# Macaron FFN on eight cores: the second layer computed on pairs of tiles with seven block products, and its quantization on ScalarE

**Profile.** One profiled execution on the slowest core, in us unless ns is written; L12 is line 12 of the kernel. 1 busy time (PEld: TensorE's weight loads), 2 busy tenths in 40 slices (PEclk: granted clock), 3 DMA queues, 4 the chain that ended last, 5 costly groups with the idle time before them and its releaser, 6 DMA issues.

```text
span 4533.1 us, 65576 instructions; the slowest of 8 cores (4519.9 to 4533.1 us)
## 1 busy us (share of the span) xinstructions
PE 4232.1 (93%) x20556; PEld 2025.0 (45%) x20615; DVE 3215.6 (71%) x4686; ACT 1804.0 (40%) x2022; POOL 1068.0 (24%) x1414
## 2 busy tenths in 40 slices
PE   3469999999999999997999977999999999999999
PEld 2434444444444444443555543444444444444444
DVE  5757777666677776765999976777666677776764
ACT  3333333333333333334889863333333333333332
POOL 0022222222222222221111102222222222222221
PEclk8679999999999999998999988999999999999999
DMA  7635433333434333333555544333333433333333
GB/s 250 197 76 107 101 85 84 84 84 84 90 92 89 84 87 84 84 73 109 157 171 174 170 150 118 86 85 84 84 84 84 91 91 89 84 87 84 84 84 70
DMA packets 775590, 471.04 MB, mean 104 GB/s; under 512 B 687032, under 2 KB 687184, under 8 KB 774480
## 3 DMA queue, kind: packets, MB, share of 16 engines
q1 hardware_dynamic: 774672, 462.66, 41.5%
q10 hardware_dynamic: 576, 4.19, 0.3%
HBM read 194.10 MB, written 104.86 MB: 66 GB/s over the span
## 4 chain that ended last, share of the span: by engine, by line
PE 82%; DVE 4%; issue 4%; ACT 2%; DMA 2%; DVEq 0%; SPq 0%; ACTq 0%
PE f_po L720 39%; PE f_pm L705 39%; PE g_pg L999 4%; DVE g_br L862 1%; DVE g_xr L886 1%; PE g_ti L987 1%; DVE g_xg L844 0%; DVE g_bnb L832 0%; DVE g_br L869 0%; DMA f_xb<-xs 0%; ACT g_sq L944 0%; PE g_to L1011 0%; DVE g_bnb L833 0%; ACT g_ar L932 0%; ACT L922 0%
## 5 line engine op out<-in xcount | busy, mean ns | idle before, releaser
L705 PE MATMUL f_pm<-w1T,f_q1T 128*128 128x512 fp8e4 x8192 | 1797.2, 380 | 73.1 <-DMA f_q1T<-f_q 72.2
L605 ACT ACTIVATE f_h<-f_h 128x1024 f32<-128x1024 f32 x512 | 539.0, 1053 | 2241.5 <-DVE f_h L518 2241.5
L705 PEld LDWEIGHTS f_pm<-w1T,f_q1T 128*128 128x128 f16 x8192 | 802.2, 98 | 1047.5 <-issue 86.1
L720 PE MATMUL f_po<-w2T_b,f_q2T 128*128 128x512 fp8e4 x4096 | 897.3, 380 | 6.1 <-DMA f_q2T<-f_q 6.1
L720 PE MATMUL f_po<-w2T_a,f_q2T 128*128 128x512 fp8e4 x4096 | 896.4, 380 | 6.1 <-DMA f_q2T<-f_q 6.1
L518 DVE SCALAR_TENSOR_TENSOR f_h<-f_pm,f_col,f_b1c 128x1024 f32<-128x1024 f32 x512 | 654.3, 1278 | 317.2 <-PE f_pm L705 317.2
L648 POOL TENSOR_TENSOR f_xb<-f_xb,f_b2c 128x1024 f32<-128x1024 f32 x128 | 301.9, 2358 | 1462.3 <-DVE f_xc L488 1462.3
L525 DVE TENSOR_REDUCE f_col<-f_h 128x1 f32<-128x1024 f32 x512 | 622.2, 1215 | 17.1 <-issue 0.6
L720 PEld LDWEIGHTS f_po<-w2T_b,f_q2T 128*128 128x128 f16 x4096 | 402.1, 98 | 491.0 <-issue 10.3
L720 PEld LDWEIGHTS f_po<-w2T_a,f_q2T 128*128 128x128 f16 x4096 | 401.4, 98 | 490.8 <-issue 9.0
L560 DVE SCALAR_TENSOR_TENSOR f_xb<-f_po,f_col,f_xb 128x1024 f32<-128x1024 f32 x128 | 164.3, 1284 | 631.9 <-PE f_po L720 631.9
(11 more groups left out here) (85 smaller groups left out, 3016.0 us busy)
## 6 DMA issues: line engine op xcount, KB each, us to landing
p_ring<-L_ffn_w SPq DMA_DIRECT2D x80, 512.0 KB, 6.4
f_xb<-L_attn_x SPq DMA_DIRECT2D x64, 512.0 KB, 4.7
xs<-f_xb SPq DMA_DIRECT2D x64, 512.0 KB, 3.1
g_xg<-xs SPq DMA_DIRECT2D x64, 512.0 KB, 5.2
g_xr<-xs SPq DMA_DIRECT2D x128, 256.0 KB, 4.3
xs<-g_xr SPq DMA_DIRECT2D x128, 256.0 KB, 5.5
f_xb<-xs SPq DMA_DIRECT2D x64, 512.0 KB, 4.6
y<-f_xb SPq DMA_DIRECT2D x64, 512.0 KB, 3.1
```

Source lines behind the costliest of these rows:

```text
L605: s.activation(hg[:, sl], hg[:, sl], AF.Gelu).then_inc(s_gelu, 1)
L705: a = t.matmul(pm[i][:, hf * 512:(hf + 1) * 512], q1T[J % 2][:, k * 128:(k + 1) * 128], w1T[:, o:o + 512], start=(k == 0), stop=(k == 7))
L720: a = t.matmul(po[:, n * 512:(n + 1) * 512], q2T[:, fc * 128:(fc + 1) * 128], w2T[:, fc * D + n * 512:fc * D + (n + 1) * 512], start=(fc = ...
```

**Timings so far.**

| | before |
|---|---|
| time, median of 3 runs | 4699.39 us (4531.24 to 4743.57) |
| profiled execution, its own time | 4534.65 us |
| its span, slowest core (all cores) | 4533.1 us (4519.9 to 4533.1) |
| mean granted TensorE clock of the cores | 0.971 to 0.975 |
| TensorE matmul busy | 4232.1 us, 93% |
| VectorE busy | 3215.6 us, 71% |
| ScalarE busy | 1804.0 us, 40% |
| GpSimd busy | 1068.0 us, 24% |
| DMA queue of the loads, stores and transposes | 462.66 MB, 41.5% of 16 engines |

**Task.**

```
def bitlinear(x, w, b):
    xq = act_quant(rmsnorm(x))      # round(x * 127 / max|x|) per token
    wq = weight_quant(w)            # round(w / mean|w|), clipped to -1..1
    return einsum('bsd,fd->bsf', xq, wq) + b

ffn(x) = bitlinear(gelu(bitlinear(x, w1, b1)), w2, b2)

x = x + 0.5 * ffn(layernorm(x))
x = x + recurrence(layernorm(x))    # gates by Wa and Wx (1024 x 1024), then a scan over tokens
x = x + 0.5 * ffn(layernorm(x))
```

**Modification.** Tiles go in pairs. The pair's quantized activations form two rows of halves (`a11`, `a12` from the even tile, `a21`, `a22` from the odd one) and `w2` four blocks, two halves of the features by two halves of the outputs. Layer two of a pair becomes seven products of 16 matmuls each in place of eight, on sums of the halves (`as1` to `as4`, four VectorE additions in f16 a pair) and on sums of the blocks (`T1`, `T2`, `T3`, `N4`, made once in the weight phase by VectorE and GpSimd). Products are added in PSUM or in `xb`: each is evicted by itself, 512 columns wide, and only three of the seven clear their PSUM bank first. The first pass of `quant2` moves from VectorE to ScalarE; `q2` becomes a single buffer; `xb` has 6 buffers for 5. The order of the work on TensorE, VectorE and the DMA queue is that of a pair. `waT` and `wxT` are stored to DRAM in the weight phase and loaded at the start of the recurrence (4 MB, not shown in the diff), and `w2T` grows from 4 MB to 7 MB in SBUF and DRAM.

```diff
-NX = 5
+NX = 6
+NCOL = 6
+B11, B12, B21, B22, T1, T2, N4 = range(7)
+T3 = B12
...
+    w2s = nc.dram_tensor("w2s", [128, 7 * 2048], F32, kind="Internal").ap()
+    gws = nc.dram_tensor("gws", [2, 128, 8 * D], BF16, kind="Internal").ap()
...
+                            if g == 0:
+                                v.wait_ge(s_tevS, 48)
+                                v.wait_ge(s_tevV, 16)
+                            p = g % 4
+                            if g < 4:
+                                v.tensor_tensor(w2_part(T1, p), w2_part(B12, p), w2_part(B11, p),
+                                                op=ALU.subtract, saturate=False).then_inc(s_wT1, 1)
+                            elif g < 8:
+                                v.wait_ge(s_wT1, p + 1)
+                                v.tensor_tensor(w2_part(T2, p), w2_part(B22, p), w2_part(T1, p),
+                                                op=ALU.subtract, saturate=False).then_inc(s_wT2, 1)
+                            elif g < 12:
+                                v.wait_ge(s_wT2, p + 1)
+                                v.tensor_tensor(w2_part(N4, p), w2_part(B21, p), w2_part(T2, p),
+                                                op=ALU.subtract, saturate=False)
...
+                    def _(g):
+                        for p in range(4):
+                            g.wait_ge(s_wT1, p + 1)
+                            g.tensor_tensor(w2_part(B12, p), w2_part(B22, p), w2_part(B12, p),
+                                            op=ALU.subtract, saturate=False)
...
-                q2 = [psb(f"_q2{i}", [128, F], F16) for i in range(2)]
-                q2T = psb("_q2T", [128, F], F16)
+                q2 = psb("_q2", [128, F], F16)
+                a11 = psb("_a11", [128, 2048], F16)
+                a12 = psb("_a12", [128, 2048], F16)
+                a21 = psb("_a21", [128, 2048], F16)
+                a22 = psb("_a22", [128, 2048], F16)
+                as1 = psb("_as1", [128, 2048], F16)
+                as2 = psb("_as2", [128, 2048], F16)
+                as4 = psb("_as4", [128, 2048], F16)
+                as3 = a21
                 bnb = psb("_bnb", [128, 12])
-                cols = [psb(f"_col{i}", [128, 32]) for i in range(3)]
+                cols = [psb(f"_col{i}", [128, 32]) for i in range(NCOL)]
                 pm = [ph.enter_context(nc.psum_tensor(f"{name}_pm{i}", [128, 1024], F32))
                       for i in range(2)]
-                po = ph.enter_context(nc.psum_tensor(f"{name}_po", [128, 1024], F32))
+                po = [ph.enter_context(nc.psum_tensor(f"{name}_po{i}", [128, 512], F32))
+                      for i in range(3)]
+                NP = NT // 2
+                PRODS = ((a11, B11, 0, 0, 0), (a12, B21, 1, 0, 0), (as2, T2, 0, 0, 1),
+                         (as1, T1, 2, 1, 1), (as3, T3, 0, 1, 1), (as4, B22, 2, 0, 1),
+                         (a22, N4, 0, 1, 0))
...
                         def q2_transpose(j, g):
                             J = J0 + j
+                            I = J // 2
+                            dst = ((a11, a12), (a21, a22))[J % 2][g // 2]
                             q.wait_ge(s_q2o, 4 * J + g + 1)
+                            if I >= 1:
+                                if J % 2 == 0:
+                                    q.wait_ge(s_pr, 7 * (I - 1) + 1 + g // 2)
+                                    q.wait_ge(s_sum, 4 * (I - 1) + 3 + g // 2)
+                                else:
+                                    q.wait_ge(s_pr, 7 * (I - 1) + 5 + 2 * (g // 2))
+                            o = (g % 2) * 1024
                             q.dma_start_transpose(
+                                dst[:, o:o + 1024].rearrange("p (k t) -> p k t", k=8),
+                                q2[:, g * 1024:(g + 1) * 1024]
                             ).then_inc(s_q2T[g], 16)
...
+                        def center2(j):
+                            J = J0 + j
                             for p in range(4):
                                 sl = slice(p * 1024, (p + 1) * 1024)
                                 v.wait_ge(s_q2, 4 * J + p + 1)
+                                v.tensor_single_scalar(q2[:, sl], q2[:, sl], 1536.0,
                                                        op=ALU.subtract).then_inc(s_q2o, 1)
 
+                        def sum_s1(i):
+                            I = J0 // 2 + i
+                            for g in range(4):
+                                wait_q2T(v, 2 * I + 1, g)
+                            if I >= 1:
+                                v.wait_ge(s_pr, 7 * (I - 1) + 4)
+                            v.tensor_tensor(as1[:], a21[:], a22[:], op=ALU.add).then_inc(s_sum, 1)
+
+                        def sum_s2(i):
+                            I = J0 // 2 + i
+                            wait_q2T(v, 2 * I, 0)
+                            wait_q2T(v, 2 * I, 1)
+                            if I >= 1:
+                                v.wait_ge(s_pr, 7 * (I - 1) + 3)
+                            v.wait_ge(s_sum, 4 * I + 1)
+                            v.tensor_tensor(as2[:], as1[:], a11[:],
+                                            op=ALU.subtract).then_inc(s_sum, 1)
+
+                        def sum_s3(i):
+                            v.tensor_tensor(as3[:], a11[:], a21[:],
+                                            op=ALU.subtract).then_inc(s_sum, 1)
+
+                        def sum_s4(i):
+                            I = J0 // 2 + i
+                            wait_q2T(v, 2 * I, 2)
+                            wait_q2T(v, 2 * I, 3)
+                            if I >= 1:
+                                v.wait_ge(s_pr, 7 * (I - 1) + 6)
+                            v.wait_ge(s_sum, 4 * I + 2)
+                            v.tensor_tensor(as4[:], a12[:], as2[:],
+                                            op=ALU.subtract).then_inc(s_sum, 1)
+
+                        def outp(i, n):
+                            I = J0 // 2 + i
+                            _, _, bank, m, hf = PRODS[n]
+                            J = 2 * I + m
+                            x = xb[J % NX][:, hf * 512:(hf + 1) * 512]
+                            v.wait_ge(s_pr, 7 * I + n + 1)
                             v.wait_ge(s_c2, 5 * J + 5)
                             v.wait_ge(s_xb2, J + 1)
+                            if n == 1:
+                                v.wait_ge(s_out, 7 * I + 1)
+                            if n == 4:
+                                v.wait_ge(s_out, 7 * I + 4)
+                            if n == 5:
+                                v.wait_ge(s_out, 7 * I + 3)
+                            v.scalar_tensor_tensor(x, po[bank][:], col(2 * i + m, C2), x,
                                                    op0=ALU.mult, op1=ALU.add).then_inc(s_out, 1)
...
+                            nxt = i + 1 < NP
+                            a, b, c = 2 * i, 2 * i + 1, 2 * i + 2
+                            if cur:
+                                evict1(a, 0)
+                                stats(b)
+                                evict1(a, 1)
+                                gmax(a, 0)
+                                quant1(b)
+                                evict1(a, 2)
+                                gmax(a, 1)
+                                center1(b)
+                            if pre:
+                                sum_s1(i - 1)
+                            if cur:
+                                evict1(a, 3)
+                                gmax(a, 2)
+                            if pre:
+                                sum_s2(i - 1)
+                                outp(i - 1, 0)
+                            if cur:
+                                gmax(a, 3)
+                                scale2(a)
+                            if pre:
+                                outp(i - 1, 1)
+                                sum_s3(i - 1)
+                                sum_s4(i - 1)
+                            if cur:
+                                center2(a)
+                            if pre:
+                                outp(i - 1, 2)
+                            if cur:
+                                evict1(b, 0)
+                                if nxt:
+                                    stats(c)
+                                evict1(b, 1)
+                                gmax(b, 0)
+                                if nxt:
+                                    quant1(c)
+                                evict1(b, 2)
+                                gmax(b, 1)
+                                if nxt:
+                                    center1(c)
+                                evict1(b, 3)
+                                gmax(b, 2)
+                            if pre:
+                                outp(i - 1, 3)
+                            if cur:
+                                gmax(b, 3)
+                                scale2(b)
```

(146 more changed lines are left out.)

112 lines of the change are left out of this document (33 added, 79 removed).

**Outcome.** The edit saved 3.6% of the run time.

The changed kernel takes 4366.66 us (median of 4 runs, 4363.97 to 4505.08), beside 4615.32 us for the kernel before (4528.45 to 4743.57). Both sets hold disturbed runs, and undisturbed against undisturbed the ratio is 0.9638, 95% interval 0.961 to 0.9666. On 4530 us that is 164 us less. The forecast was 4390 us, 4325 to 4540.

The account below looks back on a forecast made before the run. TensorE was taken to bound both FFN stages. From 4534 us: -221 (matmuls) +20 (weight phase) +8 (reload) +40 (fill and drain) +10 (steady pair) = 4391 us; predicted 4390 us, range 4325 to 4540 us.

Parts of the forecast that it names:

- 1,024 fewer matmuls: Layer two of both FFN stages: seven products for eight take 1,024 matmuls of 0.2156 us from TensorE, 221 us.
- VectorE with room: FFN stages: VectorE, after its losses and gains of work, comes to 21.2 us of 25.9 us a tile.
- f16 sums of halves: FFN pairs: four added VectorE sums of 2048 a pair, at most 2.7 us each, estimated at 1.8 us.
- ScalarE's pass: FFN tiles: the first quantizing pass, four a tile, moves to ScalarE at about 1.05 us each.
- Filling and draining by pairs: Both ends of each FFN stage: nothing covers the first quantizations and last sums, 20 us a stage.
- The steady pair: FFN: VectorE before the odd tile's first eviction is tightest, about 1 us of slack; 10 us over 64 pairs.
- the forecast's way to slower: FFN: single h and q2 buffers make TensorE wait 5 us a pair, clock falling: 4711 us; slower 0.06.
- The weight phase: Before the first FFN: twelve fp8 block sums end the phase, partly under the loads, costing 20 us.
- upper bound of 33 us: Weight phase: the most the twelve fp8 block sums could cost, by the f32 row.
- The reload of the recurrence's weights: Start of the recurrence: loading its weights again costs 8 us on the path.
- The terms outside the FFN stages: Weight-phase sums, 20 us, and reloading the recurrence's weights, 8 us: 28 us of added cost.
- those inside: FFN stages: fill and drain, 40 us, and the steady pair, 10 us: 50 us of added cost.

**Why the prediction was right, and where its terms were not.**

**The main cause.** The kernel became 3.6% faster because TensorE, busy all the time in both FFN stages, has 1,024 fewer matmuls of 128x512 to do, at 215.6 ns each. The forecast took 221 us for them; the stages shortened by 110.8 and 110.4 us. With the eighth product put back, and all else as changed, the kernel took 4590.96 us, 224 us more, and its first FFN 1786.4 us, as the 1786.0 us of the kernel before. The Trainium skill (TensorE: Matmul & The Clock Gate, Back-to-back issue gap) has about 131 ns a matmul of 512 columns in a stream of weight loads and matmuls, and about 216 ns for an isolated one, by N / 2.4 + 2.5. This kernel is such a stream and ran at 215.6 ns, so for it the measurement decides against the 131 ns.

**Moving the quantization to ScalarE is no source of gain, but in this order of work it keeps the gain whole.** In the kernel before, the move alone changed nothing: ratio 0.9993 (0.9965 to 1.002). In the changed kernel, the pass put back on VectorE behind the scale cost 34 us, as one product of each pair then waits for a PSUM bank; another place in VectorE's order was not tried. The forecast had VectorE with room (21.2 us of 25.9 us a tile; 310.9 us of 400 us, so 20.1 us, was measured). The f16 sums of halves were sized at 1.8 us and took 1.22 us; ScalarE's pass was sized at 1.05 us and took 1.14 us. The Trainium skill (VectorE: DVE Perf Modes, The perf-mode tier table) has a bf16 tensor_tensor of 2048 elements in SBUF at 1224 ns, and the trace's 1212 to 1219 ns in f16, also 16 bits wide, agree.

**Filling and draining by pairs: 40 us forecast (20 us a stage, with no figure of a trace behind it), none measured.** This was the largest miss. At the start of the first FFN TensorE does three tiles of layer one before the first product, where it did two: one more wait of 3.9 us, and the 64 matmuls behind it took 16.64 us in place of 13.98 us, with the granted clock at 0.61 from 352.9 to 360 us. The forecast counted that kind of cost and took the drain to grow as well. The drain shrank. In the kernel before, the last tile's matmuls waited 6.1 us for a transpose and then ran 16.78 us for 13.98 us, with the granted clock at 0.50 (1.2 GHz) for the first 3.3 us; in the changed one the last pair's products wait 1.1 us and run at a granted clock of 1.00, as four products of the pair before lie between layer one and them. Against the kernel before, the start of the first FFN lost 6.1 us more and the end gave 6.4 us back. That the two cancel was luck and no part of the forecast. The timelines of TensorE at the end, the kernel before first, then the one after:

```profile
4491.63 13.98 PE L720 MATMUL f_po<-w2T_b,f_q2T 128*128 128x512 fp8e4 x64
4511.69 16.78 PE L720 MATMUL f_po<-w2T_b,f_q2T 128*128 128x512 fp8e4 x64 [6.08 <-DMA f_q2T<-f_q]
```

```profile
4327.43 3.62 PE L880 MATMUL f_po<-w2T_b,f_a 128*128 128x512 fp8e4 x16
4332.19 7.07 PE L880 MATMUL f_po<-w2T_b,f_a 128*128 128x512 fp8e4 x32 [1.14 <-DVE f_xb L658]
4339.18 7.07 PE L880 MATMUL f_po<-w2T_b,f_as 128*128 128x512 fp8e4 x32
```

**The steady pair: 10 us forecast, none measured.** The tight place was put at the odd tile's first eviction. TensorE waits nowhere in the steady pair, at a granted clock of 1.00, so the forecast's way to slower (5 us of waiting a pair, 4711 us) did not come about either. When VectorE was given the 2.74 us of quantization a tile back, the wait came elsewhere, at the seventh product, for the PSUM bank of the fifth.

**The weight phase: 20 us forecast, 33.3 us measured.** The forecast took the sums to hide partly under the loads. They do not: with the sums left out the first FFN matmul starts at 277.3 us, against 312.3 us with them and 279.0 us before, and the kernel is 31.6 us faster. It also missed that GpSimd's four sums hold VectorE's up for 3.63 us each; with all sums on VectorE that stage was 8.1 us shorter. Its upper bound of 33 us counted twelve sums of 2.73 us; they took 2.28 us each but for the four of 5.91 us, 41.9 us in all, so the 33.3 us meet that bound by luck.

**The reload of the recurrence's weights: 8 us forecast, 11.5 us measured,** of which 6.6 us went away when the 4 MB were queued behind the first seven tiles of x. Not forecast was another 4.5 us ahead of the second FFN. The parked blocks grew from 4 MB to 7 MB there and their loads from 19.2 to 27.1 us. On the chain there, the load of the first tile took 22.5 us for 20.6 us and its transpose 6.7 us for 3.1 us; that the larger blocks are the reason was not tried.

**The sum.** The terms outside the FFN stages cost 50 us where 28 us were forecast, those inside none where 50 us were. The two misses, 22 us too little and 50 us too much, cancel in part, and so 4391 us was 24 us from 4367 us. The gain itself was sized right, and by its mechanism; that the total came so close is in part luck.

**What to carry to other kernels.**

Here one engine was busy for whole windows at a granted clock of 1.00: work taken from it came back at its full price, work added elsewhere was free as long as no wait of that engine came to depend on it, and relief of another engine was worth nothing by itself. Where a trace shows such windows, price a change first by what it takes from that engine. Size fill and drain from both ends' waits in the timeline: what lies between the last producer and its consumer can shorten one end as the other grows. Preparation that is made once ahead of a barrier, as the block sums here, can stand on the path in full.

**What was not expected of the hardware.**

- A VectorE sum of two fp8 tiles in SBUF (2048 elements, 2.28 us) took 5.91 us when GpSimd had just begun a sum of its own (4.14 us), and ended 2.15 us behind it; with none on GpSimd all sixteen took 2.28 to 2.29 us. The Trainium skill (SBUF — State Buffer, Who interferes with whom) says that a VectorE instruction with two SBUF inputs contends with a GpSimd one that reads SBUF, and that the ports they share are an exclusive lock; the trace agrees.
- The other way round, GpSimd's scaling of C2, one element per partition, took 1.865 us on average over the kernel before, where VectorE quantizes f32 into f16, and 0.336 us when that pass alone was moved to ScalarE. GpSimd's busy time fell from 1068 to 744 us in the changed kernel though its work in the FFN is the same. What it is in the pass that slows GpSimd was not tried.
